# Two graph-attention layers over 32 graphs: the plane scale reads one input from PSUM, and every engine gets a new order of work

**Profiler page.** One profiled execution on the slowest core, in us unless ns is written; L12 is line 12 of the kernel. 1 busy time (PEld: TensorE's weight loads), 2 busy tenths in 40 slices (PEclk: granted clock), 3 DMA queues, 4 the chain that ended last, 5 costly groups with the idle time before them and its releaser, 6 DMA issues.

```text
span 1057.2 us, 31050 instructions
## 1 busy us (share of the span) xinstructions
PE 983.3 (93%) x9622; PEld 869.7 (82%) x9622; DVE 990.3 (94%) x3859; ACT 933.4 (88%) x2884; POOL 591.5 (56%) x915
## 2 busy tenths in 40 slices
PE   4578999999999999999999999999999999999874
PEld 4577888888888888888888888888888888888664
DVE  5479999999999999999999999999999999999983
ACT  4369999998999999999999999999999999999882
POOL 3545465665556566555556655465665555566542
PEclk8689999999999999999999999999999999999997
DMA  5136676676666778676776866677777676767553
GB/s 174 34 68 101 118 129 118 123 143 109 118 122 122 124 124 143 113 122 123 124 121 122 139 125 109 119 128 117 121 143 115 120 128 118 118 121 130 110 92 80
DMA packets 435619, 124.99 MB, mean 118 GB/s; under 512 B 416512, under 2 KB 434688, under 8 KB 435456
## 3 DMA queue, kind: packets, MB, share of 16 engines
q1 hardware_dynamic: 435456, 123.01, 65.6%
HBM read 13.90 MB, written 8.39 MB: 21 GB/s over the span
## 4 chain that ended last, share of the span: by engine, by line
PE 77%; DVE 13%; issue 4%; ACT 3%; DMA 1%; SPq 1%; POOL 0%; POOLq 0%; ACTq 0%; DVEq 0%
PE bank L355 17%; PE bank L356 14%; PE bank L357 14%; PE bank L372 14%; PE bank L396 14%; DVE probs L667 4%; DVE planes L689 3%; PE bank L448 3%; ACT bank L531 2%; ACT planes L542 1%; DVE scales L682 1%; DVE ot_lo L696 1%; DMA w_raw_v<-in_L_gnn_w_qkv 1%; DVE rsums L675 1%; DVE x_in L705 1%
## 5 line engine op out<-in xcount | busy, mean ns | idle before, releaser
L531 ACT ACTIVATE bank<-probs,negmax 128x256 f32<-128x256 f32 x768 | 364.1, 476 | 15.6 <-DVE negmax L667 9.6
L542 ACT ACTIVATE planes<-bank,scales 128x256 f16<-128x256 f32 x768 | 320.1, 474 | 52.1 <-DVE scales L682 50.2
L689 DVE SCALAR_TENSOR_TENSOR planes<-bank,scales,planes 128x256 f16<-128x256 f32 x768 | 330.5, 474 | 6.4 <-ACT planes L542 3.6
L667 DVE CUSTOM_DVE_ANT_0 probs<-bank,mask 128x256 f32<-128x256 f32 x768 | 287.5, 413 | 6.0 <-PE bank L372 6.0
L396 PE MATMUL bank<-turned,v 128*64 128x256 f16 x2816 | 180.3, 276 | 19.5 <-issue 15.1
L396 PEld LDWEIGHTS bank<-turned,v 128*64 128x64 f16 (+1 forms) x2816 | 146.2, 110 | 40.9 <-issue 28.7
L372 PE MATMUL bank<-k_hi,q_hi 64*128 64x256 f32 x768 | 132.1, 330 | 20.3 <-DVE negmax L667 13.1
L531 ACT ACTIVATION_READ_ACCUMULATOR bank<-probs,negmax 128x1 f32 x768 | 150.7, 196 | 0.0
L372 PEld LDWEIGHTS bank<-k_hi,q_hi 64*128 64x128 f32 x768 | 78.2, 187 | 62.0 <-issue 52.1
L355 PE MATMUL bank<-xt_hi,w_hi_k 128*128 128x256 f32 x384 | 116.1, 302 | 13.0 <-DVE xt_lo L631 13.0
L355 PE MATMUL bank<-w_hi_o,ot_hi 128*128 128x256 f32 x384 | 115.3, 300 | 5.4 <-DVE ot_lo L696 5.3
(11 more groups left out here) (100 smaller groups left out, 2669.1 us busy)
## 6 DMA issues: line engine op xcount, KB each, us to landing
x_in<-in_x SPq DMA_DIRECT2D x32, 256.0 KB, 3.1
out<-x SPq DMA_DIRECT2D x32, 256.0 KB, 2.3
turned<-planes SPq DMA_TRANSPOSE x384, 3.2
adj_in<-in_adj SPq DMA_DIRECT2D x32, 64.0 KB, 2.4
probs<-in_L_gnn_w_qkv SPq DMA_DIRECT2D x2, 512.0 KB, 8.7
w_raw_v<-in_L_gnn_w_qkv SPq DMA_DIRECT2D x1, 512.0 KB, 5.9
w_raw_o<-in_L_gnn_w_out SPq DMA_DIRECT2D x1, 512.0 KB, 9.3
probs<-in_L_gnn_Wq SPq DMA_DIRECT2D x1, 256.0 KB, 3.1
```

The lines of the kernel that those rows point to most:

```text
L531: e = nc.scalar.activation(e_bank(layer, pair, hh)[:, ic * NODES:(ic + 1) * NODES], probs[layer][pair % 2][:, hh, ic, :], ACT.Exp, bias=ne ...
L542: a = nc.scalar.activation(planes[layer][pair % 2][:, hh, ic, 0, :], e_bank(layer, pair, hh)[:, ic * NODES:(ic + 1) * NODES], ACT.Copy, sc ...
L667: m = nc.vector.tensor_tensor_reduce(out=probs[layer][pair % 2][:, hh, ic, :], in0=s_ps[hh][:, ic * NODES:(ic + 1) * NODES], in1=mask[laye ...
L689: o = nc.vector.scalar_tensor_tensor(planes[layer][i][:, hh, ic, 1, :], e_bank(layer, pair, hh)[:, ic * NODES:(ic + 1) * NODES], scales[la ...
```

**Starting point.**

| | before |
|---|---|
| median of three runs | 1060.43 us (1058.16 to 1061.72) |
| the profiled execution | 1059.21 us, span 1057.2 us, granted clock 0.977 |
| VectorE busy | 990.3 us (94%), 3859 instructions |
| TensorE busy (matmul) | 983.3 us (93%), 9622 instructions |
| ScalarE busy | 933.4 us (88%), 2884 instructions |
| GpSimd busy | 591.5 us (56%), 915 instructions |
| chain that ended last, by engine | TensorE 77%, VectorE 13%, issue 4%, ScalarE 3% |

**Reference program.**

```python
# x: (32, 256, 256) f32, adj: (32, 256, 256) bool
def attention(x, mask, q, k, v, Wo, b):            # per head, 64 wide
    s = where(mask, q @ k.T * 64 ** -0.5, very_negative)
    return softmax(s, axis=-1) @ v @ Wo + b

# layer 0: 4 heads, mask = adj
x = layernorm(x + attention(x, adj, x @ Wq, x @ Wk, x @ Wv, Wo, bo))
# layer 1: 8 heads, mask = adj | eye, and a norm with gamma and beta inside
h = layernorm(x) * gamma + beta
x = layernorm(x + attention(h, adj | eye, *split(h @ w_qkv.T, 3), w_out.T, b_out))
```

**Patch.** The instruction of `plane_scale` was a product of the reciprocal sums with a tile that holds 2^15 in each place; both inputs lie in SBUF. It is now max(e, 2^15) times the reciprocal sums, where e is the first exponential of each chunk's row, which lies in PSUM. An exponential here is not above 1, so the maximum is always 2^15 and the product is as before. The tile `plane`, its memset and its semaphore are gone. All five lists and the map of banks are replaced; they hold the same tasks as before in another order, and for some of them the step of the pipeline in which a graph is taken moves by one (the store was at -5 and is at -6, so there is one step more, with other tasks in its place).

```diff
@@ PE_ORDER
-    ("xt", -1), ("scores", 1, 0, -3), ("proj", 1, 5, -3), ("proj", 1, 3, -3), ("scores", 1, 1, -3),
-    ("proj", 0, 1, -1), ("pv", 1, 1, -4), ("pv", 0, 0, -2), ("pv", 0, 1, -2), ("pv", 1, 2, -4),
-    ("scores", 1, 2, -3), ("wo", 0, -2), ("proj", 0, 0, -1), ("proj", 1, 4, -3), ("scores", 1, 3, -3),
-    ("pv", 1, 3, -4), ("proj", 0, 2, -1), ("ht", -2), ("scores", 0, 0, -1), ("wo", 1, -4), ("scores", 0, 1, -1),
-    ("proj", 1, 1, -2), ("proj", 1, 0, -2), ("proj", 1, 2, -2), ("pv", 1, 0, -3),
+    ("xt", -1), ("scores", 0, 0, -2), ("ht", -3), ("wo", 1, -5), ("scores", 0, 1, -2), ("proj", 1, 1, -3),
+    ("proj", 1, 0, -3), ("proj", 1, 2, -3), ("pv", 1, 0, -4), ("proj", 0, 1, -1), ("scores", 1, 0, -3),
+    ("proj", 1, 3, -3), ("pv", 0, 0, -2), ("scores", 1, 1, -3), ("pv", 1, 1, -4), ("pv", 0, 1, -2),
+    ("pv", 1, 2, -4), ("proj", 0, 0, -1), ("scores", 1, 2, -3), ("wo", 0, -2), ("proj", 1, 5, -3), ("pv", 1, 3, -4),
+    ("scores", 1, 3, -3), ("proj", 1, 4, -3), ("proj", 0, 2, -1),
...
@@ ACT_ORDER, DVE_ORDER, POOL_ORDER, SP_ORDER: replaced in the same way
...
-BANK = (0, 3, 1, 0, 3, 2, 1, 0, 1, 2, 1, 3, 0, 2, 3, 2, 3, 1, 2)
+BANK = (3, 2, 0, 3, 2, 0, 1, 3, 0, 2, 3, 0, 1, 2, 0, 2, 3, 1, 0)
...
             def plane_scale(layer, pair, hh, g):
                 dve.wait_ge(recip_done[layer], head_count(layer, g, pair, hh))
-                if (layer, pair, hh, g) == (0, 0, 0, 0):
-                    dve.wait_ge(plane_done, 1)
-                nc.vector.tensor_tensor(scales[layer][pair][:, hh, :], rsums[layer][pair][:, hh, :], plane[:],
-                                        ALU.mult).then_inc(scale_done[layer], 1)
+
+                e = e_bank(layer, pair, hh)[:].rearrange("p (c j) -> p c j", c=CH)[:, :, 0]
+                nc.vector.scalar_tensor_tensor(scales[layer][pair][:, hh, :], e, PLANE, rsums[layer][pair][:, hh, :],
+                                               ALU.max, ALU.mult).then_inc(scale_done[layer], 1)
...
-            nc.gpsimd.memset(plane[:], PLANE).then_inc(plane_done, 1)
```

More of the change, by code:

```diff
@@ L33 @@
+    ("proj", 1, 0, -3), ("proj", 1, 2, -3), ("pv", 1, 0, -4), ("proj", 0, 1, -1), ("scores", 1, 0, -3),
+    ("proj", 1, 3, -3), ("pv", 0, 0, -2), ("scores", 1, 1, -3), ("pv", 1, 1, -4), ("pv", 0, 1, -2),
+    ("pv", 1, 2, -4), ("proj", 0, 0, -1), ("scores", 1, 2, -3), ("wo", 0, -2), ("proj", 1, 5, -3), ("pv", 1, 3, -4),
+    ("scores", 1, 3, -3), ("proj", 1, 4, -3), ("proj", 0, 2, -1),
 )
 ACT_ORDER = (
-    ("raw", 1, 2, -3), ("p1", 0, 1, 0, -2), ("xt_hi", -1), ("exp", 0, 1, 1, -2), ("exp", 1, 3, 1, -4),
@@ L37 @@
[L37 to L41, removed]
@@ L42 @@
-    ("p1", 1, 2, 1, -3), ("exp", 0, 0, 0, -1), ("proj_hi", 0, 2, -1), ("exp", 0, 0, 1, -1), ("p1", 0, 0, 0, -1),
-    ("p1", 0, 0, 1, -1), ("exp", 1, 3, 0, -3), ("proj_hi", 1, 1, -2), ("exp", 0, 1, 0, -1), ("proj_hi", 1, 0, -2),
-    ("p1", 1, 3, 0, -3),
+    ("proj_hi", 0, 2, -2), ("xt_hi", -1), ("p1", 1, 2, 0, -4), ("ht_f", -3), ("p1", 1, 2, 1, -4),
+    ("exp", 0, 0, 0, -2), ("exp", 0, 0, 1, -2), ("p1", 0, 0, 0, -2), ("p1", 0, 0, 1, -2), ("proj_hi", 1, 1, -3),
+    ("exp", 0, 1, 0, -2), ("proj_hi", 1, 0, -3), ("exp", 0, 1, 1, -2), ("p1", 0, 1, 0, -2), ("p1", 0, 1, 1, -2),
@@ new lines @@
+    ("raw", 1, 2, -3), ("exp", 1, 3, 0, -4), ("exp", 1, 3, 1, -4), ("proj_hi", 0, 1, -1), ("ot_hi", 1, 0, -4),
+    ("p1", 1, 3, 0, -4), ("raw", 1, 3, -3), ("p1", 1, 3, 1, -4), ("ot_hi", 0, 0, -2), ("exp", 1, 0, 0, -3),
+    ("exp", 1, 0, 1, -3), ("ot_hi", 0, 1, -2), ("ot_hi", 1, 1, -4), ("p1", 1, 0, 0, -3), ("p1", 1, 0, 1, -3),
+    ("proj_hi", 0, 0, -1), ("ot_hi", 1, 2, -4), ("exp", 1, 1, 0, -3), ("exp", 1, 1, 1, -3), ("p1", 1, 1, 0, -3),
+    ("proj_hi", 1, 5, -3), ("ot_hi", 1, 3, -4), ("p1", 1, 1, 1, -3), ("exp", 1, 2, 0, -3), ("proj_hi", 1, 4, -3),
@@ L45 @@
+    ("exp", 1, 2, 1, -3),
 )
 DVE_ORDER = (
[L48 to L61, removed]
+    ("scale", 1, 2, 0, -4), ("proj_lo", 1, 5, -4), ("recip", 1, 2, 1, -4), ("proj_lo", 0, 2, -2),
@@ new lines @@
+    ("scale", 1, 2, 1, -4), ("max", 0, 0, 0, -2), ("p2", 1, 2, 0, -4), ("max", 0, 0, 1, -2), ("p2", 1, 2, 1, -4),
+    ("xt_lo", -1), ("recip", 0, 0, 0, -2), ("proj_lo", 1, 4, -4), ("scale", 0, 0, 0, -2), ("recip", 0, 0, 1, -2),
+    ("y", 1, -5), ("scale", 0, 0, 1, -2), ("max", 0, 1, 0, -2), ("p2", 0, 0, 0, -2), ("p2", 0, 0, 1, -2),
+    ("max", 0, 1, 1, -2), ("recip", 0, 1, 0, -2), ("proj_lo", 1, 1, -3), ("scale", 0, 1, 0, -2),
+    ("proj_lo", 1, 0, -3), ("recip", 0, 1, 1, -2), ("scale", 0, 1, 1, -2), ("p2", 0, 1, 0, -2), ("p2", 0, 1, 1, -2),
@@ new lines @@
+    ("stats", 1, -5), ("recip", 1, 3, 0, -4), ("max", 1, 0, 0, -3), ("scale", 1, 3, 0, -4), ("max", 1, 0, 1, -3),
+    ("recip", 1, 3, 1, -4), ("aggr", 1, -5), ("proj_lo", 0, 1, -1), ("scale", 1, 3, 1, -4), ("ot_lo", 1, 0, -4),
+    ("p2", 1, 3, 0, -4), ("p2", 1, 3, 1, -4), ("max", 1, 1, 0, -3), ("recip", 1, 0, 0, -3), ("ot_lo", 0, 0, -2),
+    ("scale", 1, 0, 0, -3), ("max", 1, 1, 1, -3), ("recip", 1, 0, 1, -3), ("ot_lo", 0, 1, -2),
+    ("scale", 1, 0, 1, -3), ("ot_lo", 1, 1, -4), ("p2", 1, 0, 0, -3), ("p2", 1, 0, 1, -3), ("proj_lo", 0, 0, -1),
@@ L62 @@
+    ("max", 1, 2, 0, -3), ("recip", 1, 1, 0, -3), ("y", 0, -2), ("scale", 1, 1, 0, -3), ("max", 1, 2, 1, -3),
+    ("stats", 0, -2), ("recip", 1, 1, 1, -3), ("ot_lo", 1, 2, -4), ("aggr", 0, -2), ("scale", 1, 1, 1, -3),
+    ("p2", 1, 1, 0, -3), ("max", 1, 3, 0, -3), ("p2", 1, 1, 1, -3), ("ot_lo", 1, 3, -4), ("recip", 1, 2, 0, -3),
+    ("max", 1, 3, 1, -3),
 )
 POOL_ORDER = (
-    ("proj_hi", 1, 2, -3), ("proj_lo", 1, 2, -3), ("v3", 0, 2, -2), ("mask", 1, -2), ("proj_hi", 1, 3, -3),
-    ("proj_lo", 1, 3, -3), ("x1", -3), ("rstd", 1, -5), ("bias", 1, -4), ("mask", 0, -1), ("out", -5),
@@ L67 @@
-    ("rstd", 0, -2), ("h", -2), ("bias", 0, -1), ("diag", -2), ("h_hi", -2), ("h_lo", -2), ("v2", 0, 2, -1),
+    ("h_hi", -3), ("h_lo", -3), ("v2", 0, 2, -2), ("mask", 1, -2), ("bias", 0, -2), ("mask", 0, -1),
+    ("v3", 0, 2, -2), ("diag", -2), ("x1", -3), ("proj_hi", 1, 2, -3), ("proj_hi", 1, 3, -3), ("proj_lo", 1, 3, -3),
+    ("proj_lo", 1, 2, -3), ("bias", 1, -3), ("rstd", 1, -5), ("out", -5), ("rstd", 0, -2), ("h", -2),
 )
 SP_ORDER = (
-    ("turn", 1, 2, 0, -4), ("turn", 1, 2, 1, -4), ("turn", 0, 1, 0, -2), ("turn", 0, 1, 1, -2),
@@ L72 @@
-    ("turn", 1, 3, 0, -4), ("turn", 1, 3, 1, -4), ("turn", 1, 0, 0, -3), ("store", -5), ("turn", 1, 0, 1, -3),
-    ("load_x", 0), ("turn", 1, 1, 0, -3), ("turn", 1, 1, 1, -3), ("load_adj", 0), ("turn", 0, 0, 0, -1),
-    ("turn", 0, 0, 1, -1),
+    ("turn", 0, 0, 0, -2), ("store", -6), ("turn", 0, 0, 1, -2), ("turn", 1, 2, 0, -4), ("turn", 0, 1, 0, -2),
+    ("turn", 0, 1, 1, -2), ("load_x", 0), ("turn", 1, 2, 1, -4), ("turn", 1, 3, 0, -4), ("turn", 1, 3, 1, -4),
+    ("turn", 1, 0, 0, -3), ("turn", 1, 0, 1, -3), ("load_adj", 0), ("turn", 1, 1, 0, -3), ("turn", 1, 1, 1, -3),
@@ L146, in build @@
         copied = {u: sb(f"copied{u[0]}_{u[1]}", [P, 2, NODES]) for u in COPIED}
-        plane = sb("plane", [P, CH])
         beta_size = sb("beta_size", [P, CH])
@@ L213, in build @@
         v3_done = sem("v3_done")
-        ones_done, plane_done, size_abs, size_done, sizes_done, w_abs_done = sem("ones_done"), sem("plane_done"), sem("size_abs"), sem("size_done"), sem("sizes_done"), sem("w_abs_done")
+        ones_done, size_abs, size_done, sizes_done, w_abs_done = sem("ones_done"), sem("size_abs"), sem("size_done"), sem("sizes_done"), sem("w_abs_done")
         bound_done, bound_out, bound_power, v_scale_done = sem("bound_done"), sem("bound_out"), sem("bound_power"), sem("v_scale_done")
```

**Estimate beforehand.** The prediction took VectorE, then TensorE, as bounding the steady part; about 14 us won there plus 2 to 4 us in fill and drain, from 1057 us, led to 1043 us, range 1029 to 1058.

**Effect.** Change in run time: +2.9%.

The changed kernel takes 1091.36 us (median of four runs, 1087.55 to 1097.68) against 1061.08 us for the kernel before, measured beside it (four runs, 1058.16 to 1063.24): a ratio of 1.0293, with a 95% interval of 1.0237 to 1.0349. It is 30 us slower.

A forecast was written before the change was run, and what follows sets the result against it.

The forecast's parts named there:

- The step that failed: the new orders: Order of tasks: can only reach the fill and the drain; nothing in the steady part, where TensorE is already at 98%.
- The plane scale with one input in PSUM: VectorE's plane scale: 150 to 200 ns each instead of a mean of 241, some 1.0 us less VectorE work per graph.
- the long cases: Plane scales far above the 152 ns median, up to 2245 ns: 34 us in all, presumably VectorE shut out by GpSimd.
- What that is worth: Steady part: a step of 30.1 us instead of 30.56 gives 32 x 0.45, about 14 us.
- TensorE's own work per step: Steady part: TensorE busy 589.47 us of 600 is 30.0 us per graph, and it then sets the pace.
- VectorE's 592.69 us of 600: Steady part: VectorE is the fuller engine; losing some 1.0 us per graph brings it to about 29.3 us.
- The forecast of fill and drain: 0 to 100 us and after 1020 us: the new orders and ScalarE's shorter waits for the scale give 2 to 4 us.
- The slower case named in the prediction: Chain across two steps: TensorE waits about 1 us per graph; step 31 us, about 1074 us; slower by over 0.3%: 0.10.

**Why the prediction was wrong.**

- **The main cause of the slower kernel** is the order of entries on SyncE's DMA queue. The new lists put the transpose of one head's probabilities (layer 1, pair 2, second head) behind five other transposes, the store of an output and the load of x, in a queue where each transpose of the steady part took 1.23 us or more, one after the other. Its planes had been written 15.0 us before TensorE was free for the product that needs them, and its buffer had been free for 8.7 us, yet it landed 1.07 us too late on average; in the kernel before it landed 5.6 us ahead of need. TensorE's idle time per step rose from 0.55 to 1.54 us over 27 steps, and the step from 30.77 to 32.03. Exchanging that transpose with the load of x, one entry of one list, took the kernel from 1091.4 to 1056.5 us. Moving the store to where the queue is idle as well took it to 1044.3. The reverse, that transpose two places later in the old orders with the new plane scale, cost 27 to 29 us (1033.8 to 1062.5).
- **The step that failed: the new orders.** The prediction said that they could reach only the fill and the drain, and nothing in the steady part because TensorE was already at 98% there. A full engine is only kept full if everything it needs still arrives in time; a new order can take that away. With the old plane scale the new orders alone took 1111.6 us, 52 us more than before.
- **The plane scale with one input in PSUM.** That the long cases would go, that the instruction would take no more than 200 ns, and that TensorE would then set the pace were right: 149 ns on average and 161 at the longest, where before it was 241 and 2245. The prediction only presumed that GpSimd was what held the instruction up; the trace before bears it out, as all 117 plane scales over 250 ns ended 6 to 23 ns behind a GpSimd instruction. The Trainium skill, "SBUF — State Buffer", section "Who interferes with whom", says that a VectorE instruction with two SBUF inputs contends with a GpSimd instruction that reads SBUF; the trace agrees, as the long cases vanish when one of the two inputs is in PSUM.
- **What that is worth.** Forecast were 14 us, from a step that falls from 30.56 us to the 30.1 us at which TensorE was to set the pace. Alone in the old orders the new form gave 26 us (1059.8 to 1033.8), and the step fell from 30.77 to 29.98 us. The term that was mis-sized is TensorE's own work per step: it is 29.86 us, not 30.1, because four tasks were 0.06 to 0.14 us longer each before, in time that the profile counts as matmul. Besides, the step was taken as 30.56 us, from one pair of steps, when the mean with its occasional steps of 32 us was 30.77; those late steps nearly vanish too. A smaller slip carries no weight in the sum: VectorE's 592.69 us of 600, less 1.0 us per graph, leaves 29.2 us, not 29.3.
- **The forecast of fill and drain,** 2 to 4 us to the good from the new orders, came out as 3, but by luck. The fill is 12 us shorter and the rest behind the steady steps 9 longer, and the new form alone, in the old orders, had already gained 2.2 of the 3 (4 us in the fill, 2 lost behind). With the old form the new orders gained nothing in the two together (226.9 us where it was 226.5).
- **The slower case named in the prediction** was that TensorE waits about 1 us once per graph for a bank or a transposed plane, at 1074 us. The wait came, but not by the way named, a chain of matmul, maximum, exponential, scale and planes drawn across two steps: the planes were ready in time and the queue held them. The case had been given a chance of 0.10, and at 1091 us it was under-priced: idle time of 1.54 us per step in place of the 1 us, and 0.27 us more per step than before in tasks that are not shown as idle. Some 0.19 of that 0.27 is the clock, by this estimate. In three steady stretches of the trace after (at 323, 805 and 839 us) TensorE ran at the lower level, 1.2 GHz; the window from 320 to 330 us has a mean clock of 0.83, which is 3.4 us at half speed, so 1.7 us lost. The kernel before has no such stretch between 71 and 1026 us. Three times 1.7 us over 27 steps is 0.19.
- **What stays open.** With both moves on the queue the changed kernel is still 10 us above the old orders with the new form (1044.3 against 1033.8, on two chips). Its step is 30.43 us against 29.98, and its drain is longer. 0.17 us of the step is idle time shown (0.29 against 0.12), again before the products of transposed planes; the other 0.28 us is in TensorE's tasks without a row that shows a wait, the largest parts in one projection of layer 0 (1.62 us against 1.42) and one of layer 1 (1.63 against 1.51). Whether the queue alone could remove the rest was not tried, so of the 58 us that the new orders cost with the new form (1033.8 to 1091.4) the queue is shown to make about 47.

**What to carry to other kernels.**

Where transfers share one in-order queue, list for each the time it was ready, the time it was issued and landed, and the time its reader was free: a kernel at 98% on its fullest engine can hang on a microsecond there (here 5.6 us of slack had become 1.07 us of lateness), and a model that orders the engines has to hold the queue's time per transfer too. Put loads and stores that nobody waits for where the queue is idle, not inside a burst of transposes. When two ideas come in one change, run each alone: here one was worth 26 us and the other cost 52, each alone, and the measured 30 us showed neither.

**What was not expected of the hardware.**

- The DMA queue of SyncE is held by one transpose of a 128 x 1024 f16 plane for 1.23 us at least (median 1.28, up to 2.16 in the step shown), and by a load or store there for 0.6 us; a transpose lands 3.2 to 5.0 us after its issue. Right behind the load of x a transpose took 0.4 to 0.6 us longer from issue to landing than the same one in another place (3.96 us instead of 3.57, and 4.23 instead of 3.62, means of 26 steps).

```profile
L315 SPq DMA_TRANSPOSE turned<-planes x9: 1231/1278/2157, 440.5 to 454.7; - x9
...
DMA to landing us min/median/max: 3.2/3.5/5.0
```

These are the queue's transposes of the kernel after from 440 to 456 us: their hold of the queue in ns, min, median and max, and the time from issue to landing.

- TensorE's busy time before held 0.35 us per step that no row shows as idle, nearly half of the 0.79 us per step that the kernel won with the new form of the plane scale alone.
- A wait of 4 us per step at TensorE, in the run with two transposes at the head of the queue, came with a granted clock of 0.92 from 300 to 900 us; with waits of 0.55 us per step it was 1.00, with those of the changed kernel (1.54 us) 0.99. The same matmuls took 32.24 us per step in that run and 30.49 in the changed kernel. So a late transfer costs more than its own wait once the clock falls with it.
